# SiLU of the active group for a pair of positions at once, in a two-layer GroupNorm and convolution kernel

## The edit

A pair of positions of group A now takes four activations of 512 columns, which read the pair's whole 512-column result and write into both places in PSUM; its second unit issues nothing of its own. Before a pair both places must be free (the adds of the two units before are waited for), and both units are signalled at the pair's end. The units of group A are therefore always in adjacent pairs, and all tables were formed anew: the order of units, of evictions, of squares, of statistics and of loads, for the first image too. Evictions by VectorE fall from nine to seven an image.

```diff
--- before.py
+++ after.py
@@ -75,19 +75,19 @@
 
 C_ORDER, D_ORDER = order(2, (0, 1, 4, 7, 2, 3, 5, 6)), order(3, (0, 1, 4, 7, 2, 3, 5, 6))
 A_ORDER, B_ORDER = [(0, q) for q in range(POS)], [(1, q) for q in range(POS)]
-UNITS = (B_ORDER[0:8] + A_ORDER[0:4] + C_ORDER[0:4] + A_ORDER[4:5] + C_ORDER[4:7] + A_ORDER[5:7] + C_ORDER[7:8] +
-    A_ORDER[7:8] + D_ORDER[0:8])
+UNITS = (B_ORDER[0:8] + A_ORDER[0:4] + C_ORDER[0:4] + A_ORDER[4:6] + C_ORDER[4:6] + A_ORDER[6:8] + C_ORDER[6:7] +
+    D_ORDER[0:1] + C_ORDER[7:8] + D_ORDER[1:8])
 NU = GROUPS * POS
 
-FIRST_LOADS = (A_ORDER[0:1] + B_ORDER[0:3] + A_ORDER[1:2] + B_ORDER[3:4] + A_ORDER[2:3] + B_ORDER[4:6] +
-    A_ORDER[3:4] + B_ORDER[6:8] + A_ORDER[4:8])
-HAAR_OPEN = {2: [0], 4: [1, 2]}
-
-SIZES_AT = 25
-EXP_AT = 26
-WEIGHTS_AT = 26
-
-EDGES_AT = {3: [0, 1], 13: [2], 16: [3]}
+FIRST_LOADS = (A_ORDER[0:1] + B_ORDER[0:3] + A_ORDER[1:2] + B_ORDER[3:4] + A_ORDER[2:6] + B_ORDER[4:5] +
+    A_ORDER[6:8] + B_ORDER[5:8])
+HAAR_OPEN = {2: [0], 4: [1], 11: [2]}
+
+SIZES_AT = 19
+EXP_AT = 27
+WEIGHTS_AT = 29
+
+EDGES_AT = {4: [0], 7: [1, 2], 15: [3]}
 
 
 EVENTS = {3: 0, 10: 2, 21: 3, 27: 4, 29: 1, 31: 5}
@@ -97,44 +97,45 @@
 
 BEGIN = [(0, 0), (0, 1), (0, 2), (1, 0), (1, 1), (1, 2), (0, 3), (1, 3)]
 LAST_STATS = 0
-BIAS_AT = 5
-
-OUT_DVE = {1: [1], 6: [5], 8: [8], 12: [13], 16: [16], 18: [18], 19: [19], 26: [25], 30: [30]}
-OUT_ACT = {1: [0], 2: [2], 3: [3], 4: [4], 7: [6], 8: [7], 10: [9, 10], 11: [11, 12], 14: [14], 15: [15], 18: [17],
-    21: [20], 22: [21, 22], 25: [23, 24], 27: [26], 28: [27, 28], 30: [29]}
-
-SQ_AT = {2: [0, 1], 4: [2, 3, 4], 6: [5], 7: [6], 10: [7, 8], 11: [9], 13: [10, 11], 14: [12], 16: [13, 14],
-    19: [15, 16, 17], 20: [18, 19], 22: [20, 21], 27: [22, 23], 28: [24, 25, 26], 30: [27, 28, 29, 30], 31: [31]}
-
-HAAR_OWN = {0: [4], 6: [5], 8: [6], 13: [7]}
-HAAR_NEXT = {22: [0], 24: [1], 25: [2], 31: [3]}
-
-BN_A = {2: [4, 5, 6, 7]}
-BN_C = {4: [0], 6: [1, 2], 9: [3], 10: [4, 5, 6, 7]}
-BN_D = {11: [0], 14: [1, 2], 17: [3, 4], 18: [5, 6], 20: [7]}
-BN_A_NEXT = {22: [0, 1], 28: [2], 31: [3]}
-BN_B_NEXT = {25: [0], 27: [1, 2, 3], 28: [4, 5], 29: [6, 7]}
-
-UNITS_0 = (B_ORDER[0:4] + A_ORDER[0:3] + B_ORDER[4:5] + A_ORDER[3:4] + B_ORDER[5:6] + C_ORDER[0:2] + B_ORDER[6:8] +
-    C_ORDER[2:3] + A_ORDER[4:6] + C_ORDER[3:5] + A_ORDER[6:7] + C_ORDER[5:8] + A_ORDER[7:8] + D_ORDER[0:8])
-EVENTS_0 = {2: 0, 8: 2, 22: 3, 25: 4, 28: 1, 31: 5}
-STATS_AT_0 = {(4, 2): 0, (13, 3): 2, (24, 0): 3, (27, 3): 4, (30, 3): 1}
-SQ_AT_0 = {5: [0, 1], 8: [2], 9: [3, 4, 5], 12: [6, 7, 8], 14: [9], 15: [10, 11], 16: [12, 13], 18: [14],
-    20: [15, 16], 23: [17, 18, 19], 25: [20], 26: [21, 22, 23], 28: [24], 29: [25, 26, 27, 28], 31: [29, 30, 31]}
-HAAR_OWN_0 = {0: [3, 4], 4: [5], 5: [6, 7]}
-HAAR_NEXT_0 = {12: [0], 16: [1], 19: [2], 29: [3]}
-BN_A_0 = {1: [4, 5, 6, 7]}
+BIAS_AT = 4
+
+OUT_DVE = {10: [9], 12: [13], 15: [15, 16], 18: [18], 19: [19], 26: [25]}
+OUT_ACT = {1: [0, 1], 2: [2], 3: [3], 4: [4], 5: [5], 6: [6], 8: [7, 8], 10: [10], 11: [11, 12], 14: [14], 18: [17],
+    21: [20], 22: [21, 22], 25: [23, 24], 27: [26], 28: [27], 29: [28], 30: [29, 30]}
+
+SQ_AT = {2: [0, 1], 4: [2, 3, 4], 6: [5], 7: [6], 10: [7, 8], 11: [9], 13: [10, 11], 14: [12], 16: [13], 17: [14],
+    19: [15, 16, 17, 18], 20: [19], 22: [20, 21], 27: [22, 23], 28: [24, 25, 26], 30: [27, 28, 29, 30], 31: [31]}
+
+HAAR_OWN = {0: [4], 7: [5], 9: [6], 13: [7]}
+HAAR_NEXT = {22: [0], 23: [1], 25: [2], 31: [3]}
+
+BN_A = {1: [4, 5], 2: [6], 3: [7]}
+BN_C = {4: [0], 5: [1, 2], 9: [3], 10: [4, 5, 6, 7]}
+BN_D = {11: [0], 14: [1, 2, 3], 17: [4], 18: [5], 19: [6, 7]}
+BN_A_NEXT = {22: [0], 24: [1], 30: [2], 31: [3]}
+BN_B_NEXT = {25: [0], 27: [1, 2, 3], 28: [4, 5, 6, 7]}
+
+UNITS_0 = (B_ORDER[0:6] + A_ORDER[0:2] + C_ORDER[0:2] + A_ORDER[2:4] + B_ORDER[6:8] + C_ORDER[2:4] + A_ORDER[4:6] +
+    C_ORDER[4:8] + A_ORDER[6:8] + D_ORDER[0:8])
+EVENTS_0 = {2: 0, 6: 2, 22: 3, 26: 4, 29: 1, 31: 5}
+STATS_AT_0 = {(0, 0): 0, (11, 3): 2, (22, 3): 3, (30, 1): 4, (31, 3): 1}
+SQ_AT_0 = {3: [0, 1], 4: [2], 5: [3], 7: [4, 5], 8: [6], 10: [7], 11: [8], 12: [9], 13: [10], 14: [11, 12], 15: [13],
+    16: [14], 19: [15], 21: [16], 22: [17, 18, 19], 23: [20], 26: [21, 22, 23], 27: [24, 25, 26], 29: [27, 28, 29],
+    30: [30], 31: [31]}
+HAAR_OWN_0 = {0: [3, 4], 5: [5, 6, 7]}
+HAAR_NEXT_0 = {9: [0], 14: [1], 17: [2], 25: [3]}
+BN_A_0 = {}
 BN_C_0 = {}
 BN_D_0 = {}
-BN_A_NEXT_0 = {18: [0], 30: [1], 31: [2, 3]}
-BN_B_NEXT_0 = {12: [0], 14: [1, 2, 3], 16: [4], 19: [5], 25: [6], 28: [7]}
-
-EARLY_AT = {2: [(2, 0), (2, 1), (2, 2)], 3: [(2, 3), (2, 4), (2, 5), (2, 6), (2, 7), (3, 0), (3, 1), (3, 2), (3, 3)],
-    4: [(3, 4)], 6: [(3, 5)], 7: [(3, 6)], 9: [(3, 7)]}
+BN_A_NEXT_0 = {21: [0], 23: [1], 24: [2], 28: [3]}
+BN_B_NEXT_0 = {11: [0], 12: [1], 13: [2], 15: [3, 4], 18: [5, 6], 21: [7]}
+
+EARLY_AT = {6: [(2, 0), (2, 1), (2, 2), (2, 3), (2, 4), (2, 5), (2, 6), (2, 7)], 7: [(3, 0), (3, 1), (3, 2), (3, 3),
+    (3, 4), (3, 5)], 9: [(3, 6)], 17: [(3, 7)]}
 EARLY = [item for i in sorted(EARLY_AT) for item in EARLY_AT[i]]
 
-LOADS_AT = [2, 2, 2, 2, 2, 2, 2, 2, 2, 2, 2, 2, 2, 2, 2, 2, 2, 2, 2, 2, 2, 2, 2, 2, 2, 2, 2, 2, 2, 2, 2, 2]
-V_BEFORE = [4, 6, 8, 8]
+LOADS_AT = [2, 1, 3, 1, 3, 2, 2, 2, 1, 4, 1, 3, 1, 1, 2, 3, 1, 2, 3, 2, 1, 2, 3, 2, 2, 1, 4, 4, 0, 1, 3, 1]
+V_BEFORE = [4, 5, 8, 8]
 
 EDGES_FROM = 1
 
@@ -499,13 +500,9 @@
                                accum_out=squares[:, g, q:q + 1]).then_inc(squared, 1)
                 early[1] = i + 1
 
-            def unit(N, wrap, i, products, after):
-                g, q = plan_of(N).units[i]
-                to = silu[:, (i % 2) * CHUNK:(i % 2 + 1) * CHUNK]
+            def free(N, i, products, after):
+
                 event = plan_of(N).events.get(i - 2)
-
-                if (g, q) in (A_ORDER[0], B_ORDER[0], C_ORDER[0], D_ORDER[0]):
-                    act.wait_ge(scales_ready, N * 4 + (1 if g == 1 else 1 + TURN[g]))
                 if i >= 2 and event == 4:
                     act.wait_ge(rm_ready, N * 2 + 1)
                 elif i >= 2 and event is not None and (after or event != 1):
@@ -516,22 +513,33 @@
                     act.wait_ge(bias_ready, N)
                 elif products:
                     act.wait_ge(added, N * NU - 1)
+
+            def unit(N, wrap, i, products, after):
+                g, q = plan_of(N).units[i]
+                if g == 0 and q % 2:
+
+                    return
+                if (g, q) in (A_ORDER[0], B_ORDER[0], C_ORDER[0], D_ORDER[0]):
+                    act.wait_ge(scales_ready, N * 4 + (1 if g == 1 else 1 + TURN[g]))
+                free(N, i, products, after)
                 if g == 0:
-                    pb, j = q // 2, q % 2
-                    pixels = to.rearrange("p (i a j b) -> p a b i j", a=2, j=QW, b=2)
+
+                    pb = q // 2
+                    free(N, i + 1, products, after)
                     act.wait_ge(edges_done, N * PAIRS + (pb + 1))
                     pair = u[:, pb % URING, :, :]
                     if isinstance(N, int) and N == 0:
                         pair = first_pair(pb).rearrange("p (i j) -> p i j", j=QW)
+                    pixels = silu[:, :].rearrange("p (i a j b) -> p a b i j", a=2, j=QW, b=2)
                     for a in range(2):
                         for c in range(2):
                             k = 2 * a + c
-                            last = act.activation(pixels[:, a, c, :, :], pair[:, QROWS * j:QROWS * (j + 1), :],
-                                                  ACT.Silu, scale=acts[:, k:k + 1], bias=acts[:, 4:5])
-                else:
-                    last = act.activation(to, chunk_of(g, q, wrap), ACT.Silu, scale=pas_s[:, g:g + 1],
-                                          bias=pas_b[:, g:g + 1])
-                last.then_inc(silu_done, 1)
+                            last = act.activation(pixels[:, a, c, :, :], pair, ACT.Silu, scale=acts[:, k:k + 1],
+                                                  bias=acts[:, 4:5])
+                    last.then_inc(silu_done, 2)
+                    return
+                act.activation(silu[:, (i % 2) * CHUNK:(i % 2 + 1) * CHUNK], chunk_of(g, q, wrap), ACT.Silu,
+                               scale=pas_s[:, g:g + 1], bias=pas_b[:, g:g + 1]).then_inc(silu_done, 1)
 
             def cross(n, groups):
```

## The program it belongs to

```python
# layer 0, v = group_norm(x)
xa, xp = v[:, :64], v[:, 64:]
ll = dwconv(haar_forward(xa[:, :16])[0], w_ll, ((1, 1), (1, 1)))      # 3x3
p_ll = haar_inverse(ll, z(ll), z(ll), z(ll), H, W)
# likewise p_lh from band 1 with a 1x3, p_hl from band 2 with a 3x1, p_hh from band 3 with a 3x3
y = concatenate([p_ll, p_lh, p_hl, p_hh, xp], axis=1)
x = x + silu(y * scale + shift)        # scale, shift of a batch norm with fixed statistics
# layer 1
W = softplus(P) * mask + 1e-3 * eye
x = x + einsum('oi,bihw->bohw', W, group_norm(x))
```

## Baseline

| | |
|---|---|
| median of 3 runs | 2159.84 us (2159.66 to 2160.01) |
| the profiled execution's own time, its span | 2158.34 us, 2156.6 us |
| busy PE, DVE, ACT, POOL | 90%, 86%, 80%, 61% |
| mean granted TensorE clock | 0.968 |
| HBM read, written | 269.37 MB, 268.44 MB, 249 GB/s over the span |

### Profiler output for the unedited kernel

How to read it: one execution, slowest core, us unless ns; L and a number is a source line. 1 busy time by engine, 2 the same in 40 slices (tenths; PEclk the granted TensorE clock), 3 DMA queues, 4 the chain that set the end, 5 groups by cost and what they waited for, 6 DMA issues and landing times.

```text
span 2156.6 us, 29670 instructions
## 1 busy us (share of the span) xinstructions
PE 1945.8 (90%) x8776; PEld 865.2 (40%) x8776; DVE 1856.5 (86%) x4347; ACT 1724.9 (80%) x2441; POOL 1309.4 (61%) x1492
## 2 busy tenths in 40 slices
PE   4739899898999989898998989989898998989999
PEld 2314344343434434343443434444343443434444
DVE  8888999989899998989999899999999999998500
ACT  4979879797887979788787878878797897978833
POOL 2248577675866767586676848757685875768000
PEclk9869999999999999999999999999999999999999
DMA  8318788687877878687786878878787887877344
GB/s 331 154 45 295 256 266 287 218 294 236 299 256 264 288 229 298 231 295 256 259 287 226 292 244 285 281 241 281 239 292 254 275 286 237 289 240 264 127 156 156
DMA packets 280931, 539.80 MB, mean 250 GB/s; under 512 B 23872, under 2 KB 24768, under 8 KB 280768
## 3 DMA queue, kind: packets, MB, share of 16 engines
q1 hardware_dynamic: 280768, 537.90, 74.5%
HBM read 269.37 MB, written 268.44 MB: 249 GB/s over the span
## 4 chain that ended last, share of the span: by engine, by line
DVE 38%; PE 17%; ACT 10%; issue 8%; POOLq 8%; DMA 7%; POOL 4%; DVEq 1%; SPq 1%; ACTq 0%
PE mm L387 17%; DVE bnst L733 12%; DVE xs L830 10%; POOLq L605 6%; DMA out_x<-stage 6%; POOL lv L606 4%; DVE stage L838 3%; ACT junk L498 3%; ACT silu L532 3%; ACT stage L474 3%; DVE cpad L744 3%; DVE sm L685 2%; ACT silu L529 1%; DMA xs<-in_x 1%; DVE lhs L887 1%
## 5 line engine op out<-in xcount | busy, mean ns | idle before, releaser
L387 PE MATMUL mm<-xs,lhs 64*128 64x512 f32 x8192 | 1841.3, 602 | 90.7 <-ACT stage L474 52.4
L387 PEld LDWEIGHTS mm<-xs,lhs 64*128 64x128 f32 x8192 | 792.8, 190 | 1055.1 <-issue 887.1
L830 DVE SCALAR_TENSOR_TENSOR xs<-xs,silu 128x1024 f32<-128x1024 f32 x512 | 617.8, 1214 | 82.2 <-ACT silu L529 38.5
L609 POOL TENSOR_TENSOR u<-u,lv 128x512 f32<-128x512 f32 x480 | 610.6, 1272 | 40.1
L733 DVE BATCH_NORM_STATS2 bnst<-xs 128x6 f32<-128x512 f32 x992 | 611.7, 679 | 4.0 <-DMA xs<-in_x 3.5
L498 ACT ACTIVATE junk<-xs 128x1024 bf16<-128x1024 f32 x512 | 538.2, 1051 | 82.6 <-DVE xs L830 60.3
L474 ACT ACTIVATE stage<-mm,bias 128x1024 f32<-128x1024 f32 x377 | 416.4, 1105 | 229.6 <-PE mm L387 184.6
L532 ACT ACTIVATE silu<-xs,pas_b,pas_s 128x1024 f32<-128x1024 f32 x384 | 454.8, 1198 | 65.1 <-DVE pas_b L823 33.7
L606 POOL TENSOR_SCALAR lv<-cpad,cn 128x512 f32<-128x512 f32 x480 | 332.6, 693 | 83.3 <-issue 83.3
L640 POOL TENSOR_SCALAR lv<-xs,cn 128x512 f32<-128x512 f32 x128 | 89.2, 697 | 398.1 <-DMA xs<-in_x 203.4
L529 ACT ACTIVATE silu<-u,acts 128x256 f32<-128x256 f32 x480 | 242.8, 555 | 6.1 <-POOL u L616 5.1
(11 more groups left out here) (83 smaller groups left out, 516.4 us busy)
## 6 DMA issues: line engine op xcount, KB each, us to landing
out_x<-stage SPq DMA_DIRECT2D x512, 512.0 KB, 4.2
xs<-in_x SPq DMA_DIRECT2D x928, 256.0 KB, 4.5
xs<-in_x SPq DMA_DIRECT2D x48, 512.0 KB, 11.7
stage<-in_P_t SPq DMA_DIRECT2D x1, 256.0 KB, 15.5
stage<-in_mask_t SPq DMA_DIRECT2D x1, 256.0 KB, 13.5
stage<-in_eye_t SPq DMA_DIRECT2D x1, 256.0 KB, 12.8
cn<-in_params SPq DMA_DIRECT2D x1, 143.0 KB, 2.3
```

Source lines behind the costliest of these rows:

```text
L387: last = pe.matmul(mm[m][:, bank * HALF:(bank + 1) * HALF], lhs[lanes, g, out_columns(g, m)], xs[lanes, slot(g, q, wrap), h * HALF:(h + 1) ...
L609: last = pool.tensor_tensor(acc, acc, prod, ALU.add)
L830: dve.scalar_tensor_tensor(out=x1, in0=x1, scalar=1.0, in1=silu[:, (i % 2) * CHUNK:(i % 2 + 1) * CHUNK], op0=ALU.mult, op1=ALU.add, accum_ ...
```

## On the chip

The kernel now needs 3.1% more time.

The changed kernel takes 2229.66 us (2228.35 to 2230.97, 4 runs) against 2159.93 us for the kernel before on the same chip: ratio 1.0314, 95% interval 1.0301 to 1.0327. It is 70 us slower; the forecast was 16 us faster.

The account below looks back on a forecast made before the run. No engine was taken as full, TensorE nearest, its idle time mostly put down to ScalarE's evictions. Saving 1.1 us an image, 16 us over 15 images, first image even, gave 2160 - 16 = 2144 us, range 2112 to 2176.

Parts of the forecast that it names:

- fewer waits for evictions: TensorE's waits before products for ScalarE's evictions: a third of 3.3 us an image vanishes, 1.1 us an image.
- GpSimd was called no limit: Engine loads per image: GpSimd listed at 86 busy us of about 128, TensorE nearest to full; no term for GpSimd.
- The rearranged first image I take as even: First image, with its units and loads rearranged: no gain or loss counted.
- The saving on ScalarE: Group A's activations: 16 fewer an image, 4.4 us less on ScalarE, 2.2 us given back for two evictions moved from VectorE.
- 22 us of slack: ScalarE's idle time per image; its order and load were said to count despite it.
- The lost double buffering: Pairs need both PSUM places; late evictions at four pairs, 0.4 us each, 1.6 us an image, 2184 us; slower overall 0.24.
- should cover most: Evictions, squares and statistics placed by the tables where VectorE gets nothing to add for about 3 us at a pair.

Follow-up runs that it names:

- the forced order: Kernel before, old SiLU form and other tables kept, only units reordered so group A's positions stand in adjacent pairs: 2238.44 us, ratio 1.0359.
- another order: Kernel before reordered into adjacent pairs, later images' last pair at units 22 and 23, D's statistics one step earlier: 2264.42 us; with pair form 2350.51 us.

## Afterwards

### Why the prediction was wrong

**The measured outcome and its main cause.** The kernel became 70 us slower (2159.93 to 2229.66 us), 21 us of it in the first image and 3.4 us in each of the next fifteen. The main cause is not the new SiLU itself but the order and the tables that came with it: with all of them and the old SiLU the kernel took 2276 us, 116 us more than before. The SiLU over a pair gives 46 us of that back. From image to image, the period went from 126.8 us to 132.2 with the new order and tables alone, to 134.3 with the two places in PSUM coupled as well, and to 130.3 with the wide activations.

**The step that failed.** The forecast was one gain, 1.1 us an image from fewer waits for evictions, and it charged nothing for the new order of units and the new tables: it took the first image as even and counted on the new tables to cover most of what the coupling costs in the others. By the runs this term is 116 us, 27 of them in the first image. The forecast got the saving in activations right and missed what had to be moved to have it.

**What in the order costs.** The change puts the last pair of group A at units 20 and 21, from 21 and 23. GpSimd ends this pair's convolution at nearly the same time in each image (78.2 us after the weight copies before, 79.2 after). The order alone, in the old kernel, took 2238 us, 78 us more, with 57.5 us of ScalarE's idle time put down to GpSimd. With GpSimd's convolution shortened under both orders, the same reordering cost 14 us. In that reordering GpSimd's pace is thus shown to be the cause of most of it. Part of the 78 us shows in TensorE's clock: TensorE sat idle around such a wait (4.4 of 15 us), its granted clock fell right after (0.75 over 10 us), and over the whole execution the same products took 29 us more (1841.3 to 1870.4 us, mean granted clock 0.968 and 0.955); with the short convolution they took 1844.1.

For the changed kernel itself it rests on its trace: it is 0.7 us late at unit 19, 3.7 us at unit 21, with a wait of 1.9 us for GpSimd in each image, and one unit fewer (20, not 21) has been begun when the convolution ends. From there to the next image's weight copies it takes 51.0 us, before 48.6. Its clock is nearly that of the kernel before (0.965, was 0.968), and its products take only 5 us more.

**GpSimd was called no limit.** The forecast listed its 86 busy us of 128 and dropped it. Busy share says nothing of a chain: the convolution is a row of pairs of operations, 0.69 and 1.27 us each, each waiting for the last, and the chain that ended last had 8% in GpSimd's queue and 4% in its operations. ScalarE's wait for it was 5.1 us in the old kernel, which I did not read as what it was, an order that just met it. The Trainium skill, page "GPSIMD Engine Reference", section "Engine selection", says that GpSimd is about twice as slow as VectorE on two-input elementwise work and near line rate on one-input work. The trace agrees: GpSimd's two-input operation took 1272 ns on 128x512, VectorE's add 1214 ns on twice the columns; of one input, GpSimd's took 693 ns on 128x512 and VectorE's eviction 1281 ns on 128x1024.

**"The rearranged first image I take as even".** This part of the failed step had nothing behind it. The first image's tables alone took the old kernel to 2187 us, 27 us more. The trace shows how a part comes about: B's statistics wait 5.00 us behind a convolution on TensorE that starts 6.6 us later (0.57 us before), and C's wait 5.40 us for eight squares put in one place.

**The saving on ScalarE.** The forecast took 4.4 us an image off ScalarE, gave 2.2 of it back for two more evictions, and let the lighter engines save 1.1 us an image. The first figure was right: 4.6 us measured. The Trainium skill, page "ScalarE: Activation LUTs", section "What ACT_TABLE_LOAD costs", gives 186 ns and 0.833 ns a column for an activation, 93 ns more for each pointer operand, and an overlap of 93 ns between two in a row. By that page four of 512 columns would take 2.8 us as an estimate; four took 2.89 us in the trace. What it is worth was sized too low: going from 256 to 512 columns and nothing else brought the kernel from 1.0602 to 1.0314 of the time before, 62 us, and the period by 4.0 us. Between the two profiled executions 27 us are products that ran at a higher granted clock (0.954 and 0.965 on the mean). That ScalarE had 22 us of slack an image did not keep its work from counting. Moving two evictions, 2.2 us an image, from VectorE to ScalarE may then cost too; this was not tried alone.

**The lost double buffering.** It was named as the strongest way to slower, at 1.6 us an image. Coupling the two places alone cost 15 us by the ratios to the kernel before (1.0533 to 1.0602, give or take 7 us), 1 to 2 us an image, so it was a fair size for a real term. That the new tables "should cover most" of it did not hold: in the changed kernel ScalarE sits idle 61.4 us in front of group A's activations for adds of VectorE, in the kernel before 0.4 us. In the old tables with the forced order the pair form lost 62 us net, in another order 86 us.

**What stays open.** The tables of the change cost 116 us with the old SiLU, of which 27 are the first image's. How the other 89 us divide among the order, the evictions, the loads and the earlier second convolution was not tried. Their period, 132.2 us, equals that of the forced order with the old tables, but it is not made up in the same way. With the forced order GpSimd ends the last pair 0.3 us later than before in the image, and the rest of the image takes 4.9 us more. With all tables of the change these are 2.1 and 3.2 us, ScalarE's idle time for GpSimd is 44.7 us in all and not 57.5, and a wait for the factors of the second normalisation is new, 28.3 us. The attempt to put the last pair later brought a wait of 5 us for other scales with it and settles nothing. Whether the lower clock is a cost of its own or only follows the waits was not separated.

### What to carry to other kernels

When a change forces an order, look first at which unit stands at the place where a slower engine hands over, and count the units left behind it: here an order changed by a few places cost 78 us, more than the 46 us that the new form gains. The busy share of the slow engine does not show this; its dependent chain does, and so does a wait that is small but there in every image, as ScalarE's for GpSimd was here (5.1 us in 15 images). A form and its tables are judged apart: run the new tables with the old form and the new form with the old order before either is believed.

### What was not expected of the hardware

A saving of 4.6 us an image on ScalarE, 76% busy, shortened the image by 4.0 us, and about 1.8 us of this was TensorE doing the same products faster (1873.4 and 1846.0 us in all, granted clock 0.954 and 0.965). In the forced order with the old SiLU it showed the other way round: ScalarE's waits came with idle time on TensorE, and a lower granted clock right after it. And taking time off GpSimd's convolution (its result ready at 74.3 us and not at 78.2 after the weight copies) gave the old order 7 us in sixteen images, but the forced one 69.
